# A decoder layer on one core: fewer unread products, the last group's spreads in banks of their own, and the first rows repeated by TensorE

## The chip, the core and the metric

The kernel runs on one core of a Trainium2 chip. Five engines work from instruction streams of their own and meet only at semaphores: TensorE (PE, matrix products into the eight banks of the accumulator memory, PSUM), VectorE (DVE, elementwise work, scans, reductions), ScalarE (ACT, functions and copies), GpSimd (POOL) and SyncE (SP, which here only issues transfers). The metric is the device time of one execution in microseconds (us), the median of several runs. TensorE's clock has two levels, 1.2 and 2.4 GHz; the profile gives the granted clock of a stretch as a share of the full one, 0.50 to 1.00.

## The reference

One layer over 8 sequences of 128 tokens with 256 channels, in three residual steps, each followed by a layer norm without weights:

```python
gates, values = split(x @ W.T + b)              # linear recurrence
h_t = sigmoid(gates_t) * h_{t-1} + tanh(values_t);           x = layernorm(x + h)
y_t = (e1*aa + e2*v_t) / (e1*bb + e2)           # wkv over the context v, running maximum
x = layernorm(x + y)
h = silu(x @ W_up.T + b_up) @ W_down.T + b_down # 256 -> 1024 -> 128
q = h @ W_q.T; sim = q . keys                   # 8 heads, 2 halves, 45 keys each
top 8 of each half, top 8 of their 64 sums      # 64 slots a token: an expert index below 2048
z = silu((h . down_embed[index]) * softmax(score))
x = layernorm(x + sum_slots z * up_embed[index])
```

The expert index is kept as a row number a (index // 16, 0 to 127) and a column number b (index % 16).

## The kernel before

**Tiling.** A group is two sequences (256 tokens), so there are four groups, 0 to 3. For each group the kernel does the mixers (recurrence, norm, wkv, norm) and then the experts. `one_round(experts, mixers, ahead)` is written once for each engine and interleaves the experts of one group with the middle of the next (`mixers`) and the start of the one after (`ahead`). Ahead of the first round stands a prologue of group 0, and behind the last round the experts of group 3 alone (below: the tail). Every order is written out by hand in each engine's stream; nothing is scheduled by a planner, and an engine that waits at a semaphore holds up all that stands behind it in its stream.

**Experts.** All products of h with down_embed are made as Z (`z`, `z_rest`; three bfloat16 parts, stored by ACT in `z`). The slot's row number a goes as bfloat16 numbers (`a16`) to DRAM (`a_scratch`) and comes back repeated over all 128 partitions into `oh_row`, in four quarters of 32 tokens (`rows` on SP, L334 and L340). DVE compares each quarter with the partition's number (`row(g, n)`, L894), which makes one-hot rows. `gather(g, n, piece)` on PE (192 products with 16 columns for a quarter's 32 tokens in two pieces of 96 each, half a quarter a piece) picks the row of Z; DVE picks the column (`gather` L902, `gather_sum` L908). `weigh` and `weigh1/weigh2` make the slot's weight, `wcols` (L929) the weighted one-hot columns. SP turns the one-hot rows by transposing transfers (`turn_rows`, L351), quarters 0 and 1 into a tile of their own, quarters 2 and 3 back over quarters 0 and 1 of `oh_row`, therefore only when all gathers of the group are done. `spread(g, n)`, n = 0 to 7, on PE makes the token's weight for each expert in two alternating banks, ACT copies it (`spread`, L570), PE turns it (`turn`, L1248, one bank), ACT stores it (`turned`, L574), and `outp` (L1267) and, for the second sequence of the group, `outp_rest` (L1199, in the next round) multiply it with up_embed. `slots` on PE (L1189) transposes column number and softmax weight.

**Unread products.** `filler(count, into)` on PE makes `count` products of 128x128 float32 that nobody reads. They stand in the prologue, and `outp_rest(-1, ...)` in round 0, where there is no group before, makes two of them for each product that it stands for, 32 in all. A wait for DVE's wkv step 5 of group 0 (the reciprocal, L792) stands ahead of the second prologue block of 20.

**Prologue.** On PE: 14 fillers, `attn(0)` (recurrence weights), 24 fillers, mean and variance of the first norm with 8 fillers between, `attn(1)`, 20 fillers, mean and variance of the second norm, `up(0)`, `score_weights` (W_q with the keys, 8 products), `down(0)`, `sim`, the z steps, `slots(0)`, `attn(2)`, 10 fillers, round 0.

In the profile every product made through the helper `mm` has line L1076, so tiles tell them apart: `mean_w,mean_w` (shown as `bank<-mean_w`) are the fillers, `xT,wa` attn, `y,mean_w` and `sq,mean_w` the norms, `oh_row` alone score_weights, `aa,wup` up, `wdn` down, `hT,deT` z, `Z,oh_row` gather, `wcol` spread. A float32 product shows as two records, so 14 fillers are x28.

## Time and profile before

| | us |
|---|---|
| median of 3 runs | 421.67 (420.84 to 421.97) |
| the profiled execution | 420.75 |
| its span in the trace | 418.8 |
| PE busy / DVE / ACT / POOL | 366.7 / 286.8 / 171.6 / 13.1 |
| PE's share of the chain that ended last | 65% |
| mean granted clock of TensorE | 0.902 |

The profiled execution is 1.95 us longer than its span (launch and end), and 0.9 us below the median. The prologue takes the span up to about 96 us, round 0 about 96 to 191, the tail 353 to 418.8.

### The profile page before, as it was taken

To read this page: it belongs to the slowest core of one execution; us is meant where nothing else is said; L and a number is where in the kernel's file an instruction comes from. 1 tells how busy PE (TensorE), PEld (TensorE's weight loads), DVE (VectorE), ACT (ScalarE), POOL (GpSimd) and SP (SyncE) were. 2 spreads that over 40 slices of the span, in tenths; PEclk is the share of its full clock that TensorE was granted. 3 is DMA by queue.
4 is the path that set the end of the run, shared out by engine and by line. 5 is a ranking of instruction groups with operands and counts; after the bars stand their busy time and mean duration, and the time that the engine had idled before them with its cause. 6 is when DMAs were issued, how large, how long until landed. Compare 5 with 4: busy or idle time off the path is not lost.

```text
span 418.8 us, 13277 instructions
## 1 busy us (share of the span) xinstructions
PE 366.7 (88%) x5824; PEld 319.7 (76%) x5824; DVE 286.8 (68%) x959; ACT 171.6 (41%) x329; POOL 13.1 (3%) x23
## 2 busy tenths in 40 slices
PE   8865892899999987899999988999998799998696
PEld 7845681668989866789898777888976688987585
DVE  2397568968543689879976899799759955277002
ACT  2352264670202344794014478920334596012510
POOL 8000001030000000000000000000000000000000
PEclk9966998796556995999999999999998899986999
DMA  7900000036740900066919000858290027928300
GB/s 261 353 32 25 27 1 0 2 136 271 116 116 2 202 4 27 1 264 157 195 30 216 8 3 1 336 106 170 47 183 4 2 89 317 163 70 116 90 2 25
DMA packets 76953, 43.64 MB, mean 104 GB/s; under 512 B 68960, under 2 KB 74080, under 8 KB 74592
## 3 DMA queue, kind: packets, MB, share of 16 engines
q1 hardware_dynamic: 75504, 42.00, 40.1%
q8 instruction: 46, 0.75, 0.7%
q10 hardware_dynamic: 1392, 0.80, 0.6%
q14 instruction: 11, 0.09, 0.1%
HBM read 24.83 MB, written 1.18 MB: 62 GB/s over the span
## 4 chain that ended last, share of the span: by engine, by line
PE 65%; DVE 16%; ACT 7%; issue 6%; DMA 4%; SPq 1%; POOL 0%; POOLq 0%; DVEq 0%
PE bank L1076 45%; PE bank L1267 8%; PE bank L1199 6%; PE bank L1248 4%; ACT Z L540 3%; DVE sidx L814 3%; DMA oh_row<-oh_row 2%; PE bank L1171 2%; DVE wcol L929 2%; DVE sval L809 2%; DVE rstd L726 1%; DMA oh_row<-a_scratch 1%; SPq L351 1%; ACT A L574 1%; PE bank L1263 1%
## 5 line engine op out<-in xcount | busy, mean ns | idle before, releaser
L1076 PEld LDWEIGHTS bank<-Z,oh_row 128*64 128x64 bf16 x3072 | 67.6, 129 | 9.9 <-issue 9.7
L1076 PE MATMUL bank<-Z,oh_row 128*64 128x16 bf16 x3072 | 71.4, 207 | 2.6 <-issue 1.7
L540 ACT CAST Z<-bank 128x512 bf16<-128x512 f32 x96 | 50.1, 605 | 6.5 <-PE bank L1076 5.5
L1076 PE MATMUL bank<-mean_w 128*128 128x128 f32 x232 | 39.6, 342 | 6.7 <-DVE scr L792 4.7
L1076 PE MATMUL bank<-hT,deT 128*128 128x256 f32 x128 | 36.4, 410 | 8.7 <-DVE sidx L814 8.7
L1076 PEld LDWEIGHTS bank<-mean_w 128*128 128x128 f32 x232 | 37.6, 252 | 7.6 <-issue 5.0
L1076 PEld LDWEIGHTS bank<-hT,deT 128*128 128x128 f32 x128 | 31.4, 306 | 12.2 <-issue 10.6
L1267 PE MATMUL bank<-ue,A 128*128 128x256 f32 x160 | 38.2, 389 | 0.0
L1267 PEld LDWEIGHTS bank<-ue,A 128*128 128x128 f32 x160 | 36.7, 307 | 0.7
L929 DVE TENSOR_TENSOR wcol<-oh_col,w 64x1536 bf16<-64x1536 bf16 x32 | 30.4, 949 | 2.3 <-PE bank L1076 1.9
L574 ACT COPY A<-bank 128x512 f32<-128x512 f32 x32 | 18.9, 592 | 31.4 <-PE bank L1248 31.4
L894 DVE TENSOR_SCALAR oh_row<-oh_row,row_id 128x4096 bf16<-128x4096 bf16 x16 | 20.1, 1284 | 15.0 <-DMA oh_row<-a_scratch 14.9
L1076 PE MATMUL bank<-oh_row,wcol 128*32 128x128 bf16 x768 | 19.3, 265 | 12.5 <-issue 8.8
L1076 PE MATMUL bank<-aa,wup 128*128 128x256 f32 x128 | 28.9, 381 | 1.5 <-DVE aa L728 1.5
L1076 PEld LDWEIGHTS bank<-oh_row,wcol 128*32 128x32 bf16 x768 | 16.7, 156 | 16.2 <-issue 12.9
L1076 PEld LDWEIGHTS bank<-aa,wup 128*128 128x128 f32 x128 | 23.9, 189 | 5.2 <-issue 1.8
L464 ACT ACTIVATE warm<-eps 128x1 f32<-128x1 f32 x8 | 1.6, 203 | 63.4 <-DVE aa L719 56.0
L1199 PE MATMUL bank<-ue,A 128*128 128x256 f32 x96 | 27.6, 420 | 0.0
L1248 PE MATMUL bank<-ident,AT 128*128 128x128 f32 x128 | 23.3, 311 | 2.7 <-ACT A L574 2.1
L1171 PE MATMUL bank<-Z,neg_ident 128*128 128x512 bf16 x64 | 20.5, 382 | 5.5 <-ACT Z L540 5.1
L809 DVE MAX8 sval<-bank 128x8 f32<-128x45 f32 x128 | 15.0, 195 | 15.0 <-issue 14.8
L726 DVE RECIPROCAL rstd<-rstd 128x256 f32<-128x256 f32 x8 | 14.0, 1751 | 16.2 <-ACT rstd L470 16.2
(159 smaller groups left out, 550.2 us busy)
## 6 DMA issues: line engine op xcount, KB each, us to landing
oh_row<-a_scratch SPq DMA_DIRECT2D x16, 1024.0 KB, 8.1
ue<-up_embed SPq DMA_DIRECT2D x1, 2048.0 KB, 12.5
xT<-xT_in SPq DMA_DIRECT2D x4, 256.0 KB, 3.0
vT<-ctxT_in SPq DMA_DIRECT2D x4, 256.0 KB, 3.7
wup<-W_upT SPq DMA_DIRECT2D x1, 1024.0 KB, 7.3
deT<-down_embed_T SPq DMA_DIRECT2D x1, 1024.0 KB, 7.1
out<-AT ACTq DMA_DIRECT2D x3, 256.0 KB, 5.6
wa<-attn_WT SPq DMA_DIRECT2D x1, 512.0 KB, 4.3
```

What stands on the lines that cost most here:

```text
L540: nc.scalar.copy(Z3[:, part, 2 * n:2 * n + 2, :].rearrange("p b t -> p (b t)"), ps_ring[n % 4][:, :]).then_inc(s_zpart[part], 1)
L574: nc.scalar.copy(A[:, :, :, n * BANKP:(n + 1) * BANKP].rearrange("p r b t -> p t r b"), ps_turn[:, :].rearrange("p (t r b) -> p t r b", t= ...
L726: (first_step, mix_step)[n](g, nc.vector.reciprocal(rstd[:, :], rstd[:, :]))
L809: last = nc.vector.max(sval[:, r, hf, h, :], ps[:, h * NK:(h + 1) * NK])
L814: last = nc.vector.max_index(sidx[:, r, hf, h, :], sval[:, r, hf, h, :], ps[:, h * NK:(h + 1) * NK])
L894: nc.vector.tensor_scalar(o, o, row_id[:, 0:1], None, ALU.is_equal).then_inc(s_ohr, 1)
L929: last = nc.vector.tensor_tensor(wcol[rows, n % 2, :, r * NB:(r + 1) * NB, :], oh_col[rows, :, c].unsqueeze(1).broadcast_to([SLOTS, 3, NB, ...
L1076: return nc.tensor.matmul(out_, lhsT, rhs, start=start, stop=stop)
L1171: nc.tensor.matmul(ps_ring[n % 4][:, :], neg_ident[:, :], Z3[:, part, 2 * n:2 * n + 2, :].rearrange("p b t -> p (b t)"), start=False, stop ...
L1199: last = nc.tensor.matmul(ps_out[1][:, 0:D], A[:, 1, b, :], ue[:, b, :], start=False, stop=b == NB - 1, skip_group_check=True)
L1248: last = nc.tensor.transpose(ps_turn[:, q * P:(q + 1) * P], AT[:, n % 2, q * P:(q + 1) * P], ident[:, :])
L1267: last = nc.tensor.matmul(ps_out[r][:, 0:D], A[:, r, b, :], ue[:, b, :], start=False, stop=b == NB - 1, skip_group_check=True)
```

## The change

1. Prologue: the filler blocks shrink from 14, 24, 8, 20, 8 and 10 to 9, 14, 7, 11, 7 and none. `score_weights` moves from behind `up(0)` to ahead of the block of 11, on PE and on ACT; the wait ahead of it is for wkv step 4 instead of 5; `attn(2)` moves on PE from ahead of round 0 to behind its first quarter of gathers.
2. Round 0: `outp_rest(-1, ...)` makes nothing.
3. Group 0, quarter 0 of the one-hot rows: PE repeats the row numbers of four tokens into a bank (`first_rows`, 8 times 4 products with a broadcast column of -identity, so the accumulator holds -a), DVE multiplies with -1 and compares from there into `oh_row`. The transfer of that quarter is left out. `gather(0, 0, 0)` waits for four of the eight compares, `gather(0, 0, 1)` for all. On DVE `row(0, 0)` goes, and wkv's last two operations of group 1 (which make y, `wkv_out`) move behind the three other quarters and `col(0)`.
4. All groups: the transfer of a16 to DRAM waits for `a16` itself (`s_a16`) instead of for the end of `choose4`; on ACT `choose2` stands behind `z_step(3)` instead of ahead of it.
5. Tail: the spreads of group 3 use banks 6 and 5 instead of 2 and 1, the odd quarters' selected columns a tile of their own, group 2's output a tile of its own (in x1), stored by sequence. Spreads 0 and 1 and a turn stand between the last gathers of quarter 3; `outp_rest(2)` is spread over six pieces (3, 3, 3, 3, 2, 2) instead of four; from spread 5 on, turn n-1 follows spread n, where it was turn n-2. Group 2's output norm is split by sequence and moved on DVE and ACT.

```diff
@@ PE, first rows (new)
+            def first_rows(i):
+                pe.wait_ge(s_a16, 1)
+                if i == 3:
+                    pe.wait_ge(s_zpart[2], 6 + BASE)
+                if i >= 4:
+                    pe.wait_ge(s_rowused, i - 3)
+                for j in range(ROWT):
+                    t = i * ROWT + j
+                    last = mm(ps_rows[i % 4][:, j * P:(j + 1) * P], neg_ident[:, t:t + 1].broadcast_to([P, P]), a16[:, :],
+                              True, True)
+                last.then_inc(s_rowps, 1)
@@ DVE, first rows (new)
+            def first_rows():
+                for i in range(QP // ROWT):
+                    dve.wait_ge(s_rowps, i + 1)
+                    nc.vector.tensor_scalar(oh_row[:, i * ROWT:(i + 1) * ROWT, :].rearrange("p t s -> p (t s)"),
+                                            ps_rows[i % 4][:, :], -1.0, row_id[:, 0:1], ALU.mult, ALU.is_equal
+                                            ).then_inc(s_ohr if i == QP // ROWT - 1 else s_rowused, 1)
@@ DVE, before round 0
             choose4(0)
+            first_rows()
             wkv2(1)
-            row(0, 0)
+            denominators(1)
             row(0, 1)
-            wkv3(1)
+            invert(1)
             row(0, 2)
             row(0, 3)
             col(0)
+            wkv_out(1)
@@ PE, outp_rest
-                if g < 0:
-                    filler(2 * count, ps_ring[2])
@@ PE, prologue
             pe.wait_ge(s_const, 1)
+            filler(9, ps_out[1])
+            attn(0)
             filler(14, ps_out[1])
-            attn(0)
-            filler(24, ps_out[1])
             mean(0, 0)
-            filler(8, ps_out[1])
+            filler(7, ps_out[1])
...
-            pe.wait_ge(s_wkv_step, 5)
-            filler(20, ps_out[1])
+            pe.wait_ge(s_wkv_step, 4)
+            score_weights()
+            filler(11, ps_ring[1])
             mean(0, 1)
-            filler(8, ps_out[1])
+            filler(7, ps_ring[1])
...
-            slots(0)
-            attn(2)
-            pe.wait_ge(s_zpart[2], NBANK + BASE)
-            filler(10, ps_ring[2])
+            for i in range(QP // ROWT):
+                first_rows(i)
+                if i == 3:
+                    slots(0)
@@ ACT, tail
-            out_stats(GROUPS - 2)
             silu_table()
             weigh(GROUPS - 1, 0)
-            store(GROUPS - 2)
-            weigh(GROUPS - 1, 1)
+            out_stats_last(GROUPS - 2, 0)
+            silu_table(1)
+            store_held(GROUPS - 2, 0)
             spread(GROUPS - 1, 0)
             spread(GROUPS - 1, 1)
-            for n in range(2, NBANK):
+            weigh(GROUPS - 1, 1)
+            turned(GROUPS - 1, 0)
+            spread(GROUPS - 1, 2)
+            turned(GROUPS - 1, 1)
+            spread(GROUPS - 1, 3)
+            out_stats_last(GROUPS - 2, 1)
+            store_held(GROUPS - 2, 1)
+            for n in range(4, NBANK):
                 turned(GROUPS - 1, n - 2)
                 spread(GROUPS - 1, n)
```

What PE's stream holds between the z steps and the up projection of round 0, before (`Z,neg_ident` is the last z product, `ident,bp` is slots, `xT,wa` attn(2), `mean_w` alone the fillers, `Z,oh_row` the gathers):

```order
L1171 MATMUL bank<-Z,neg_ident 128x512 x5
L1189 MATMUL bank<-ident,bp 128x128 x2
L1076 MATMUL bank<-xT,wa 128x256 x8
L1076 MATMUL bank<-mean_w 128x128 x10
L1076 MATMUL bank<-Z,oh_row 64x16 x96
L1076 MATMUL bank<-mean_w 128x128 x4
L1076 MATMUL bank<-Z,oh_row 64x16 x96
L1076 MATMUL bank<-mean_w 128x128 x4
```

And with the change (`a,neg_ident` are the repeated rows):

```order
L1221 MATMUL bank<-Z,neg_ident 128x512 x5
L1126 MATMUL bank<-a,neg_ident 128x128 x16
L1239 MATMUL bank<-ident,bp 128x128 x2
L1126 MATMUL bank<-a,neg_ident 128x128 x16
L1126 MATMUL bank<-Z,oh_row 64x16 x192
L1126 MATMUL bank<-xT,wa 128x256 x8
L1126 MATMUL bank<-Z,oh_row 64x16 x288
L1126 MATMUL bank<-y,mean_w 128x256 x2
L1126 MATMUL bank<-Z,oh_row 64x16 x192
L1126 MATMUL bank<-sq,mean_w 128x256 x2
```

The fillers are gone from between the gathers, sixteen and sixteen small products stand around slots, and attn(2) has moved behind two pieces of gathers.

On DVE between the last operation of `choose4` and the first column pick of round 0, before (`oh_row<-oh_row` are the compares, `scr` without more the wkv work of group 1, L792 the reciprocal):

```order
L874 TENSOR_TENSOR bp<-esc,esum 128x128
L781 TENSOR_TENSOR scr<-scr,vT 128x512
L784 SCALAR_TENSOR_TENSOR aa<-scr 128x512
L785 SCALAR_TENSOR_TENSOR bb<-scr 128x512
L894 TENSOR_SCALAR oh_row<-oh_row,row_id 128x4096 x2
L790 TENSOR_TENSOR scr<-scr,bb 128x512
L791 TENSOR_TENSOR scr<-scr 128x512
L792 RECIPROCAL scr<-scr 128x512
L799 TENSOR_TENSOR scr<-scr 128x512
L800 TENSOR_TENSOR y<-scr,x 128x512
L894 TENSOR_SCALAR oh_row<-oh_row,row_id 128x4096 x2
L885 TENSOR_TENSOR oh_col<-bT,iota_b 128x16x32 x4
```

And with the change:

```order
L911 TENSOR_TENSOR bp<-esc,esum 128x128
L931 TENSOR_SCALAR oh_row<-bank,row_id 128x512 x8
L809 TENSOR_TENSOR scr<-scr,vT 128x512
L812 SCALAR_TENSOR_TENSOR aa<-scr 128x512
L813 SCALAR_TENSOR_TENSOR bb<-scr 128x512
L818 TENSOR_TENSOR scr<-scr,bb 128x512
L819 TENSOR_TENSOR scr<-scr 128x512
L938 TENSOR_SCALAR oh_row<-oh_row,row_id 128x4096
L822 RECIPROCAL scr<-scr 128x512
L938 TENSOR_SCALAR oh_row<-oh_row,row_id 128x4096 x2
L922 TENSOR_TENSOR oh_col<-bT,iota_b 128x16x32 x4
L831 TENSOR_TENSOR scr<-scr 128x512
```

Eight compares out of PSUM stand ahead of the wkv work where one compare of a loaded quarter goes, and the operation that makes y (`y<-scr,x`) has moved behind the last three compares and `oh_col`.

PE's stream from the last output product of group 2 on, before (`ident,AT` are the turns, `ue,A` the output products):

```order
L1199 MATMUL bank<-ue,A 128x256 x4
L1076 MATMUL bank<-Z,oh_row 64x16 x384
L1076 MATMUL bank<-oh_rowT,wcol 32x128 x144
L1248 MATMUL bank<-ident,AT 128x128 x4
L1076 MATMUL bank<-oh_rowT,wcol 32x128 x48
L1248 MATMUL bank<-ident,AT 128x128 x4
L1076 MATMUL bank<-oh_row,wcol 32x128 x48
L1248 MATMUL bank<-ident,AT 128x128 x4
L1076 MATMUL bank<-oh_row,wcol 32x128 x48
L1248 MATMUL bank<-ident,AT 128x128 x4
```

And with the change:

```order
L1126 MATMUL bank<-Z,oh_row 64x16 x96
L1247 MATMUL bank<-ue,A 128x256 x2
L1126 MATMUL bank<-oh_rowT,wcol 32x128 x48
L1126 MATMUL bank<-Z,oh_row 64x16 x96
L1126 MATMUL bank<-oh_rowT,wcol 32x128 x48
L1313 MATMUL bank<-ident,AT 128x128 x4
L1126 MATMUL bank<-Z,oh_row 64x16 x96
L1126 MATMUL bank<-oh_rowT,wcol 32x128 x48
L1313 MATMUL bank<-ident,AT 128x128 x4
L1126 MATMUL bank<-oh_rowT,wcol 32x128 x48
L1313 MATMUL bank<-ident,AT 128x128 x8
L1126 MATMUL bank<-oh_row,wcol 32x128 x96
```

Two spreads and a turn have moved ahead of the last gather, and two turns stand in a row ahead of the spreads of the third turned quarter.

## Rows read from the trace of the kernel before

**Rows 1.** The page, chain that ended last by line: share of the span

```profile
PE bank L1076 45%; PE bank L1267 8%; PE bank L1199 6%; PE bank L1248 4%; ACT Z L540 3%; DVE sidx L814 3%; DMA oh_row<-oh_row 2%; PE bank L1171 2%; DVE wcol L929 2%; DVE sval L809 2%; DVE rstd L726 1%; DMA oh_row<-a_scratch 1%; SPq L351 1%; ACT A L574 1%; PE bank L1263 1%
```

**Rows 2.** PE in time, prologue: start, us, line, tiles, count, [idle <-releaser]

```profile
2.05 5.32 PE L1076 MATMUL bank<-mean_w 128*128 128x128 f32 x28 [2.05 <-POOL mean_w L399]
...
10.67 5.52 PE L1076 MATMUL bank<-mean_w 128*128 128x128 f32 x48
...
24.72 6.31 PE L1076 MATMUL bank<-xT,wa 128*128 128x256 f32 x16 [5.00 <-DMA xT<-xT_in]
35.68 6.89 PE L1076 MATMUL bank<-mean_w 128*128 128x128 f32 x40 [4.65 <-DVE scr L792]
...
57.14 1.91 PE L1076 MATMUL bank<-oh_row 128*128 128x90 f32 x16
```

**Rows 3.** DVE in time, prologue: the sums that make y of group 0

```profile
13.71 0.69 DVE L742 TENSOR_TENSOR y<-y,xT 128x512 f32<-128x512 f32 x1
...
38.35 0.69 DVE L800 TENSOR_TENSOR y<-scr,x 128x512 f32<-128x512 f32 x1
```

**Rows 4.** ACT in time, prologue

```profile
7.42 0.20 ACT L435 ACTIVATE w_neg<-decay 128x2 f32<-128x2 f32 x1 [3.48 <-DMA bup<-b_up]
...
9.23 0.84 ACT L447 ACTIVATE gates<-bank,ba_half 128x254 f32<-128x254 f32 x2 [1.51 <-PE bank L1076]
...
31.80 0.72 ACT L459 ACTIVATE gates<-gates,half 128x508 f32<-128x508 f32 x1
```

**Rows 5.** PE in time, end of z steps and round 0

```profile
88.96 0.39 PE L1171 MATMUL bank<-Z,neg_ident 128*128 128x512 bf16 x1 [0.59 <-ACT Z L540]
...
96.17 2.07 PE L1076 MATMUL bank<-Z,oh_row 128*64 128x16 bf16 x96 [0.92 <-DVE oh_row L894]
98.17 1.99 PE L1076 MATMUL bank<-mean_w 128*128 128x128 f32 x8
...
104.76 2.73 PE L1076 MATMUL bank<-Z,oh_row 128*64 128x16 bf16 x96
...
129.82 3.20 PE L1076 MATMUL bank<-mean_w 128*128 128x128 f32 x16
...
134.95 7.19 PE L1076 MATMUL bank<-aa,wup 128*128 128x256 f32 x32
```

**Rows 6.** DVE in time, before round 0, and an operation out of PSUM

```profile
87.77 0.29 DVE L874 TENSOR_TENSOR bp<-esc,esum 128x128 f32<-128x128 f32 x1
...
94.74 1.29 DVE L894 TENSOR_SCALAR oh_row<-oh_row,row_id 128x4096 bf16<-128x4096 bf16 x1 [3.70 <-DMA oh_row<-a_scratch]
97.41 1.29 DVE L894 TENSOR_SCALAR oh_row<-oh_row,row_id 128x4096 bf16<-128x4096 bf16 x1 [1.38 <-DMA oh_row<-a_scratch]
...
104.16 0.69 DVE L800 TENSOR_TENSOR y<-scr,x 128x512 f32<-128x512 f32 x1
...
371.11 1.00 DVE L947 TENSOR_SCALAR AT<-bank,mv,vo 128x256 f32<-128x256 f32 x2
```

**Rows 7.** Stretches: us, busy of PE, PEld, DVE, ACT, POOL, granted clock, DMA, GB/s

```profile
96.00:98.00 2.00, 1.83 (x93) 1.86 (x95) 0.62 (x2) 0.00 (x0) 0.00 (x0) 1.00 1.03 430
...
100.00:102.00 2.00, 2.00 (x73) 1.91 (x74) 1.97 (x2) 0.00 (x0) 0.00 (x0) 0.50 0.53 217
...
396.00:398.00 2.00, 0.63 (x4) 0.42 (x4) 0.00 (x0) 1.57 (x3) 0.00 (x0) 1.00 0.00 0
```

**Rows 8.** PE in time, tail

```profile
374.59 4.59 PE L1076 MATMUL bank<-Z,oh_row 128*64 128x16 bf16 x164 [0.77 <-issue]
...
392.76 1.00 PE L1076 MATMUL bank<-oh_row,wcol 128*32 128x128 bf16 x48 [1.73 <-DMA oh_row<-oh_row]
...
396.64 0.63 PE L1248 MATMUL bank<-ident,AT 128*128 128x128 f32 x4 [0.77 <-ACT A L574]
...
399.33 1.16 PE L1263 MATMUL bank<-ident,x2keep 128*128 128x128 f32 x8 [0.67 <-ACT A L574]
```

**Rows 9.** SP's transfer issues in time, tail

```profile
379.22 10.50 SPq L351 DMA_TRANSPOSE oh_row<-oh_row  x2
```

112 lines of the change are left out of this document (77 added, 35 removed).

## The prediction

> **What bounds the kernel.** I read the page's chain first: PE holds most of it, 45% by the one helper line [rows 1], so what counts is what PE is busy with and where PE itself waits. Then PE in time through the prologue [rows 2], the sums of DVE that it waits for [rows 3], ACT beside them [rows 4], PE and DVE from the z steps into round 0 [rows 5, 6], TensorE's granted clock [rows 7] and the tail [rows 8, 9]. The reader is to see three things. Ahead of both norms of the prologue PE is still at fillers when y has long been ready. In round 0 PE is never idle, but fillers of about 2.0 us stand between pieces of gathers, and the clock granted there is 0.50. In the tail PE waits for the transposing transfers, which start when the last gather ends.
>
> **Prologue, first norm.** 14 fillers take 5.32 us, 0.38 each [rows 2]; five fewer would let attn(0) start 1.9 us earlier. ACT can begin its tanh only behind the biases' scaling at about 7.7 (the exp at 7.42 and one more), and begins at 9.23 now [rows 4]: 1.5 us come through to y. y ends at 13.71 + 0.69 = 14.40 [rows 3], so at 12.9 with the change. The 24 fillers run from 10.67 to about 16.1, 0.22 each [rows 2]; attn(0) ends at about 9.1 with the change, and 14 fillers end at 12.2. The mean then waits for y: 12.9 against 16.1, a gain of 3.2 us. The filler that goes between mean and variance stood beside ACT's squares: nothing.
>
> **Prologue, second norm.** DVE works through its wkv 3.2 us earlier, so y, which ended at 38.35 + 0.69 = 39.04 [rows 3], ends at 35.8. Now the 20 fillers start at 35.68, with the clock down, and end at about 42.4 [rows 2]: 3.4 us behind y. With the change PE waits for ACT's gates, which end at 31.80 + 0.72 = 32.5 [rows 4]; they hang on attn(1), which waits for its x at 24.72 [rows 2], a transfer behind the bulk weights, so I leave both where they are. From 32.5: score_weights 1.91 us at full clock [rows 2], 11 fillers at 0.22 to 0.24 for 2.6, end 37.0. That is behind y (35.8), and the mean gains 42.4 - 37.0 = 5.4 us, the 3.2 of the first norm in it. If the clock has fallen by 32.5, both take twice as long, 4.5 us more, bounded by the 6.89 that 20 fillers took with it down [rows 2]; they then end at up to 41.5 and the gain is 0.9. If nothing but y counts it is 6.6. I take 5.4: PE is idle 1.5 us where it was 4.65.
>
> **score_weights.** It stands between up and down in PE's stream at 57.14 for 1.91 us [rows 2]; gone from there, down starts that much earlier, and ACT's two copies leave ACT's queue too. I take 1.8. Down's last products need ACT's last silu, about 1 us behind up, which six earlier products cover. **Sum of the prologue: 7.2 us** (2.7 to 8.4).
>
> **First rows and round 0.** All times in this part are those of the trace before, the 7.2 us not taken off. PE comes to the repeated rows only behind its last z product at 88.96 + 0.23, about 89.2 [rows 5], and DVE, whose stream holds the compares ahead of the wkv work, is done with the slots at 87.77 + 0.29 = 88.1 [rows 6] and waits for it until 89.6. The price of a compare out of PSUM with 512 elements is not in the trace. Two such operations with 256 elements take 1.00 us together [rows 6], so one takes 0.50: twice the elements cost no less than that and no more than twice as much, 0.50 to 1.00. Part of an operation is a fixed start, so I take less than the middle, 0.70. Eight: 5.7 us, to 95.3. The first four end at 92.5, and the gathers can start at 93.0 (96.17 before [rows 5]). DVE's batch in total: it loses its two waits for the transfers, 3.70 and 1.38, and a compare of 1.2 [rows 6], and gets 5.7 and the wait of 1.5: 0.9 us later at its end. y of group 1, now at 104.16 + 0.69 [rows 6], comes behind compares and columns at 110.
>
> PE before: the pieces, at 2.07 us with the clock at 1.00 and 2.73 at 0.50, and fillers, from 96.17 to 134.95 [rows 5, 7]. 32 fillers: five stretches of 2.07, one of 1.99 and one of 3.20, 15.5 us in all (the first and the last are shown [rows 5]). DVE's wait for PE hid nothing of it, so they were all in the path. With the change: two pieces 93.0 to 98.4 (2.73 each, the second bounded by the compares at 95.3), attn(2) in their midst with the clock down. Its price is that of attn(1), which also began with the clock down: 6.31 us against 3.6 with it up (half of 7.19 for the double number [rows 2, 5]). So 104.7. Then a piece at 2.05 and one at 2.5 to 109.2, one at 2.73 to 112.0, mean (y is there at 110) 1.9 to 113.9, two pieces to 119.3, variance 1.9 to 121.2, the norm behind it on ACT and DVE 3.2 to 124.4, the last piece beside it. Up starts at 124.4 instead of 134.95: 10.5 us. But up ran at 1.00 before, since the fillers at 129.82 had raised the clock (sixteen records in 3.20 us, where the eight at 98.17 took 1.99; 7.19 us for its 32 records [rows 5]); it now begins at 0.50 and pays the 2.7 us of attn(1)'s start. **Round 0: 7.8 us.** With the clock at 1.00 throughout it would be 16 (up at 119); with the compares at 1.00 us each, 2.4 less.
>
> The waits added: gather's first piece waits for four compares, behind it stands all of PE's stream; PE's fifth repeat waits for DVE's first compare, which is three compares ahead of use. The transfers of quarters 1 to 3 start 1.2 us earlier and DVE comes to quarter 1 only at about 99.8, where it had it at 97.41 before [rows 6]: they stay hidden. choose2 behind z_step(3) delays the exponentials by some 1.6 us, which only the softmax weights and slots need, later on: nothing, up to 0.5 either way in each of three rounds.
>
> The Trainium skill ("TensorE: Matmul & The Clock Gate", section "Why this matters for your kernels") advises keeping PE busy without gaps so that the clock stays up, which speaks against taking out fillers. Here the fillers stood between the gathers and the clock granted was 0.50 all the same [rows 7]; by the page the removal would cost what half clock costs, by the rows it costs that only in up. This is weighed as the slower rival below.
>
> **Tail.** Ahead of the last gather's end (379.2 [rows 8]) stand two spreads of 1.0 and a turn of 0.63 more [rows 8], 2.6 us; against it the wait of 0.77 goes and the third quarter no longer runs as one block with the clock down (4.59 for 164 records, 2.07 for 96 at full clock, about 1 us). Last gather: 1.0 later. The transfers are issued behind it, 10.50 us for the two [rows 9], and PE goes on 13.6 us after the gather's end, at 392.76 before [rows 8]. From there to the output products were 6.6 us, with four turns in a row with ACT's stores, 1.40 a pair (0.63 and 0.77 [rows 8]); now the turn of spread 4 is made while PE waits: 5.2. So -0.4 us, if the clock holds. But PE now has less to do while the transfers run: two turns stand behind ACT, whose queue holds the store of group 2's second half, and that waits for DVE's last weighted columns. If the clock falls there, spreads, turns and the first output products run at half: up to 2.7 for the start of dense products (as attn(1)) and about as much for spreads and turns, +5 in all. I take **+1.0 us**, nearer to the clock held or soon raised.
>
> The Trainium skill (same page, section "Part 4: PE-mode transpose") says that products in transpose mode do not count as PE activity for the clock. The trace disagrees: between 396 and 398 PE made nothing but a turn, and 1.00 was granted, also in the output products behind it [rows 7, 8]. By the page the tail would take the +5.
>
> **Sum.** 420.75 (the profiled execution; its span is 418.8) - 7.2 - 7.8 + 1.0 = 406.75. The median of the runs shown is 0.9 above that execution; I forecast 407.2.
>
> **Rivals.**
> 1. Round 0 stays at full clock, since attn(2) stands in its midst and carries it: 16 instead of 7.8, 399.0. For it: a piece of gathers began at 1.00 and kept it [rows 7]. Against it: it was gone by 100, with fillers between [rows 7], and behind attn(2) stand almost only gathers.
> 2. The clock falls where little is left to hold it: in the tail (+4 more) or at score_weights (+4.5): 411 to 412.
> 3. DVE becomes the bound: compares out of PSUM at 1.0 us, y 2.4 us later, mean, norm and up behind it: 409.6.
> 4. Slower: the clock stays at 0.50 from the gathers of round 0 through up, down, the z steps and the output products of that round, because no filler raises it. At up's rate of 7.19 us for 32 records [rows 5], up, the z steps and the output products (32 records each) and down (16) are 25 us of work at full clock, which half clock would double: 22.5 more than the 2.7 counted, 429.7. It decides from 14 us of such work at half clock on. Against it: attn(1) and the fillers at 35.68 began at half clock and were through in 6.31 and 6.89, not doubled.
> 5. The change doesn't do what it says: the tail's new order gives nothing and round 0 is held by DVE as before; only the prologue and a part are left, 412.
>
> **Chances.** Forecast 0.50, rival 1 0.16, rival 2 0.17, rivals 3 and 5 0.12, rival 4 0.05. The forecast's own range is 404 to 410. With rival 1 and most of 2, 3 and 5: 399.5 to 412.5, 0.8. A measurement of this kernel tells about 0.3% (1.3 us) from no change: faster 0.94, within 0.3% 0.02, slower 0.04.
>
> **What would show it.** The mean of the first norm at about 12.9 and of the second at about 37; score_weights at 32.5 for 1.9 us at a granted clock near 1.00; down right behind up. Compares of 0.7 us each, the first gather at 86 and up of round 0 at 117 in the new trace's time, with 0.50 granted between. The last gather 26 to 28 us behind the first of group 3, and 5 to 7 us between the last transfer and the output products. Wrong would be: a granted clock of 1.00 through round 0, or 0.50 through its up and down or through the tail's output products; PE waiting for y ahead of round 0's mean; compares near 1 us.

## The result and the profile of the changed kernel

415.62 us median (414.87 to 417.04) against 421.25: ratio 0.9871, 95% interval 0.9836 to 0.9906. The forecast was 407.2 with a range from 399.5 to 412.5. The direction was right; the gain was 5.6 us where 14 were expected. The profiled execution took 415.28 us, its span is 413.5. One kernel's executions scatter by some us (those of the kernel before lay between 416.4 and 423.9), those over 1.5% above its fastest are left out of the ratios but not of the medians, and the profiles of e4, e8 and e13 are of such executions.

From the profile's page: work per engine, the line on the gathers, and the queue that brings instructions:

```profile
PE 350.3 (85%) x5713; PEld 299.7 (72%) x5720; DVE 293.6 (71%) x967; ACT 174.0 (42%) x332; POOL 13.4 (3%) x23
q8 instruction: 45, 0.74, 0.7%
L1126 PE MATMUL bank<-Z,oh_row 128*64 128x16 bf16 x3072 | 71.0, 208 | 8.7 <-issue 8.4
```

TensorE's own waits in the gathers grew from 2.6 us to 8.7, and 8.4 of them are named issue: it waited for nothing that semaphores show. PE in time after the change (start, us, line, tiles, count, idle before):

```profile
13.01 1.10 PE L1126 MATMUL bank<-y,mean_w 128*128 128x256 f32 x4 [0.59 <-DVE y L770]
29.33 2.02 PE L1126 MATMUL bank<-oh_row 128*128 128x90 f32 x16 [1.54 <-ACT gates L476]
36.26 1.10 PE L1126 MATMUL bank<-y,mean_w 128*128 128x256 f32 x4 [2.41 <-DVE y L832]
...
81.06 0.39 PE L1221 MATMUL bank<-Z,neg_ident 128*128 128x512 bf16 x1 [0.59 <-ACT Z L561]
...
84.90 2.06 PE L1126 MATMUL bank<-Z,oh_row 128*64 128x16 bf16 x96
87.22 1.85 PE L1126 MATMUL bank<-Z,oh_row 128*64 128x16 bf16 x63 [0.26 <-DVE oh_row L931]
90.91 1.08 PE L1126 MATMUL bank<-Z,oh_row 128*64 128x16 bf16 x33 [1.83 <-issue]
91.91 6.33 PE L1126 MATMUL bank<-xT,wa 128*128 128x256 f32 x16
98.17 4.28 PE L1126 MATMUL bank<-Z,oh_row 128*64 128x16 bf16 x207
102.75 1.86 PE L1126 MATMUL bank<-Z,oh_row 128*64 128x16 bf16 x81 [0.29 <-issue]
104.53 2.07 PE L1126 MATMUL bank<-y,mean_w 128*128 128x256 f32 x4
106.54 1.29 PE L1126 MATMUL bank<-Z,oh_row 128*64 128x16 bf16 x42
109.41 3.59 PE L1126 MATMUL bank<-Z,oh_row 128*64 128x16 bf16 x128 [1.58 <-issue]
114.24 0.76 PE L1126 MATMUL bank<-Z,oh_row 128*64 128x16 bf16 x22 [1.23 <-issue]
...
120.17 9.31 PE L1126 MATMUL bank<-aa,wup 128*128 128x256 f32 x32 [0.51 <-DVE aa L756]
...
142.24 1.25 PE L1126 MATMUL bank<-oh_row,wcol 128*32 128x128 bf16 x48 [1.90 <-issue]
...
149.07 1.51 PE L1126 MATMUL bank<-oh_row,wcol 128*32 128x128 bf16 x48 [3.45 <-issue]
...
178.75 2.04 PE L1126 MATMUL bank<-Z,oh_row 128*64 128x16 bf16 x96
...
191.45 1.15 PE L1126 MATMUL bank<-Z,oh_row 128*64 128x16 bf16 x50
193.21 1.07 PE L1126 MATMUL bank<-Z,oh_row 128*64 128x16 bf16 x46 [0.61 <-issue]
...
198.52 0.62 PE L1126 MATMUL bank<-Z,oh_row 128*64 128x16 bf16 x23 [0.64 <-issue]
...
200.78 2.73 PE L1126 MATMUL bank<-Z,oh_row 128*64 128x16 bf16 x96
...
373.69 0.88 PE L1126 MATMUL bank<-Z,oh_row 128*64 128x16 bf16 x36 [0.63 <-issue]
...
377.77 1.09 PE L1313 MATMUL bank<-ident,AT 128*128 128x128 f32 x4 [2.27 <-ACT A L595]
...
384.47 1.09 PE L1313 MATMUL bank<-ident,AT 128*128 128x128 f32 x4 [3.12 <-ACT A L595]
...
388.83 1.01 PE L1126 MATMUL bank<-oh_row,wcol 128*32 128x128 bf16 x48
...
394.03 1.16 PE L1328 MATMUL bank<-ident,x2keep 128*128 128x128 f32 x8 [0.68 <-ACT A L595]
```

Read the prologue first: the last z product stands 7.9 us earlier than in [rows 5]. The first gather comes 11.3 us earlier, but up only 14.8 and down 12.65, where the forecast had 17.7 and 15.0. Then look at the idles named issue in the gathers. Between the one at 90.91 and the one at 102.75 stand 33 + 16 + 207 = 256 products, each with its weight load: 512 instructions. From there to 109.41 it is 81 + 4 + 42 = 127 products, and from there to 114.24 it is 128. Where the engine stops, it stops a multiple of 256 instructions behind the stop before. The profile's instruction queue says why: 45 transfers with 0.74 MB, 16 KB each, for 11,433 products and loads of TensorE (11,542 with its semaphore instructions), 256 a transfer. The instructions themselves are loaded in pages of 256 (from here on, a page is such a block), and a piece of gathers (192 instructions in 2.05 us) can run through them faster than they come. The transfers' own times bear this out: the page before the idle at 90.91 landed at 89.60, and in all the profiles together there are 117 idles named issue in gathers, each of which ended 1.2 to 1.7 us behind the end of such a transfer. Not every wait named issue is one of these: the spreads at 142.24 and 149.07 also waited, but the last page had landed 3.4 and 4.3 us before they started, and the kernel before had the same two waits (1.88 and 2.71 us).

By stage, as span time saved up to that point: 7.9 at the last z product; 12.65 at down of round 0; 12.1 at the first gather of round 1; 8.6 at up of round 1 (3.5 given back, with two idles and the clock down behind the second); 8.0 at the first gather of the last group; 5.3 at the end.

### The profile page after: what moved, and what is told of

Its sections match the earlier page's. It is cut to its first block, busy times and chain, and to the rows that moved or that the text cites. A ratio compares the mean times of both kernels' runs of the same rounds, so it can differ in the third digit from the quotient of the medians.

```text
span 413.5 us, 13073 instructions
## 1 busy us (share of the span) xinstructions
PE 350.3 (85%) x5713; PEld 299.7 (72%) x5720; DVE 293.6 (71%) x967; ACT 174.0 (42%) x332; POOL 13.4 (3%) x23
## 4 chain that ended last, share of the span: by engine, by line
PE 64%; DVE 16%; ACT 11%; issue 9%; POOL 0%; ACTq 0%; POOLq 0%; DVEq 0%
PE bank L1126 42%; PE bank L1332 8%; PE bank L1247 7%; ACT Z L561 6%; PE bank L1313 4%; DVE sidx L851 3%; DVE wcol L973 2%; DVE sval L846 2%; PE bank L1221 2%; ACT A L595 1%; DVE rstd L754 1%; DVE oh_row L931 1%; PE bank L1328 1%; DVE scr L822 1%; ACT L481 1%
## 5 line engine op out<-in xcount | busy, mean ns | idle before, releaser
L1126 PEld LDWEIGHTS bank<-Z,oh_row 128*64 128x64 bf16 x3072 | 66.5, 126 | 17.4 <-issue 17.2
L1126 PEld LDWEIGHTS bank<-hT,deT 128*128 128x128 f32 x128 | 31.6, 305 | 12.3 <-issue 10.6
L1332 PE MATMUL bank<-ue,A 128*128 128x256 f32 x160 | 38.2, 389 | 0.0
L1332 PEld LDWEIGHTS bank<-ue,A 128*128 128x128 f32 x160 | 36.7, 307 | 0.7
L1126 PE MATMUL bank<-aa,wup 128*128 128x256 f32 x128 | 31.0, 401 | 2.0 <-DVE aa L756 2.0
L595 ACT COPY A<-bank 128x512 f32<-128x512 f32 x32 | 18.9, 591 | 27.1 <-PE bank L1313 25.9
L1126 PEld LDWEIGHTS bank<-aa,wup 128*128 128x128 f32 x128 | 25.4, 201 | 6.4 <-issue 2.4
L1247 PE MATMUL bank<-ue,A 128*128 128x256 f32 x96 | 29.4, 437 | 0.0
L1126 PE MATMUL bank<-oh_row,wcol 128*32 128x128 bf16 x768 | 19.6, 267 | 10.5 <-issue 9.7
L591 ACT COPY AT<-bank 128x512 f32<-128x512 f32 x32 | 18.9, 591 | 21.6 <-PE bank L1126 17.7
L938 DVE TENSOR_SCALAR oh_row<-oh_row,row_id 128x4096 bf16<-128x4096 bf16 x15 | 18.8, 1285 | 9.1 <-DMA oh_row<-a_scratch 9.0
L1247 PEld LDWEIGHTS bank<-ue,A 128*128 128x128 f32 x96 | 23.3, 308 | 1.3
L1313 PEld LDWEIGHTS bank<-ident,AT 128*128 128x128 f32 x128 | 15.9, 158 | 11.3 <-issue 8.2
L1126 PE MATMUL bank<-xT,wa 128*128 128x256 f32 x64 | 18.9, 459 | 5.9 <-DMA xT<-xT_in 5.9
```

The lines of the kernel that those rows point to most:

```text
L591: nc.scalar.copy(AT[:, n % 2, :], pair_of(g, n)[:, :]).then_inc(s_at, 1)
L595: nc.scalar.copy(A[:, :, :, n * BANKP:(n + 1) * BANKP].rearrange("p r b t -> p t r b"), ps_turn[:, :].rearrange("p (t r b) -> p t r b", t= ...
L938: nc.vector.tensor_scalar(o, o, row_id[:, 0:1], None, ALU.is_equal).then_inc(s_ohr, 1)
L1126: return nc.tensor.matmul(out_, lhsT, rhs, start=start, stop=stop)
L1247: last = nc.tensor.matmul(ps_out[1][:, 0:D], A[:, 1, b, :], ue[:, b, :], start=False, stop=b == NB - 1, skip_group_check=True)
L1313: last = nc.tensor.transpose(ps_turn[:, q * P:(q + 1) * P], AT[:, n % 2, q * P:(q + 1) * P], ident[:, :])
```

## Experiments

**Four stretches.** Each kernel is read in one profile, to about 0.1 us, by four stretches: A from the first of the last z products of group 0 to up of group 1, B and C from first gather to up in rounds 1 and 2, D from the last group's first gather to the end. "First idle" is how many products of round 1 (gathers and ue, from the first gather) precede its first idle named issue, and its length. e6 has 14.1 us of its own ahead of A. The kernel before ran beside all of them at 421.4 to 422.2 us.

| kernel | us | ratio, 95% interval | A | B | C | D | first idle |
|---|---|---|---|---|---|---|---|
| before | 421.25 | | 49.3 | 27.4 | 27.4 | 65.7 | 476, 0.52 |
| changed | 415.62 | 0.9871 (0.984 to 0.991) | 42.5 | 30.9 | 28.0 | 68.4 | 450, 0.61 |
| e1 same again | 417.18 | 0.9878 (0.980 to 0.996) | 42.7 | 29.2 | 30.9 | 67.6 | 450, 0.82 |
| e2 old tail | 416.55 | 0.9887 (0.985 to 0.993) | 42.4 | 29.0 | 28.0 | 66.6 | 450, 0.56 |
| e3 gathers first | 424.04 | 1.0093 (1.005 to 1.014) | 41.9 | 32.4 | 29.1 | 75.0 | 450, 0.88 |
| e4 gathers dense | 422.96 | 1.0007 (0.997 to 1.005) | 42.9 | 29.2 | 32.4 | 71.7 | 450, 0.88 |
| e5 fillers back | 426.66 | 1.014 (1.004 to 1.024) | 44.6 | 35.9 | 31.6 | 68.5 | 386, 1.33 |
| e6 shifted by 128 | 435.19 | 1.0319 (1.022 to 1.042) | 39.4 | 32.8 | 36.8 | 67.8 | 386, 2.84 |
| e7 late transposes, round 0 | 414.87 | 0.9832 (0.973 to 0.993) | 39.1 | 29.3 | 28.1 | 69.8 | 450, 0.88 |
| e8 attn between | 416.94 | 0.9882 (0.977 to 0.999) | 43.1 | 31.0 | 30.7 | 71.4 | 450, 0.65 |
| e9 late transposes, all | 408.25 | 0.972 (0.962 to 0.982) | 38.5 | 26.6 | 26.8 | 68.1 | none |
| e10 hidden 64 | 414.17 | 0.9864 (0.973 to 1.000) | 38.7 | 29.6 | 28.5 | 66.6 | 418, 1.15 |
| e11 hidden 128 | 421.73 | 1.0041 (0.999 to 1.009) | 39.4 | 32.2 | 31.3 | 67.8 | 386, 1.96 |
| e12 hidden 192 | 414.02 | 0.9852 (0.980 to 0.990) | 40.0 | 27.1 | 27.3 | 72.0 | 354, 0.21 |
| e13 prologue, 40 too many | 418.96 | none (408.8 to 424.1) | 41.6 | 32.7 | 31.2 | 67.6 | 456, 0.55 |
| e14 no first rows | 416.62 | 0.9891 (0.983 to 0.995) | 39.5 | 30.9 | 30.9 | 67.7 | 452, 0.81 |
| e15 before, late transposes | 418.78 | 0.996 (0.991 to 1.001) | 49.3 | 26.8 | 26.8 | 68.0 | none |
| e16 late and 64 | 409.13 | 0.9801 (0.972 to 0.988) | 39.6 | 26.7 | 26.7 | 67.1 | none |
| e17 prologue, exact count | 407.77 | 0.9725 (0.964 to 0.982) | 40.6 | 27.4 | 27.3 | 67.2 | 476, 0.53 |
| e18 late, no first rows | 407.37 | 0.9657 (0.958 to 0.974) | 37.2 | 26.7 | 26.7 | 71.2 | none |

**Theories.** I: TensorE outruns the loading of its instructions where gathers follow each other; the idle sits at a page boundary, and the granted clock falls behind it. A: only the clock. B: the transposing transfers hold up the loading. C: the loss in round 1 was chance.

**e1, the changed kernel again.** No edit.

> The changed kernel once more, unchanged. If the 3.4 us that round 1 gave back after the change (two idles named issue at 193 and 198 us, the granted clock at 0.50 from 199.6 to 206.5 us, the gather at 200.78 at 2.73 us) belong to the program, they stand in this execution at the same places: up of group 2 at about 209.7 us and a time of 415 to 416 us. If they were chance (rival C), up of group 2 stands at about 206 us here and the time near 412 us.

The idle stood at product 450 again, round 1 took 29.2 us and round 2 30.9. Not chance as to place; which of the two rounds loses the clock varies (413.2 to 419.0 us over four executions), so C holds for the size of a single round's loss only.

**e2, the tail as before.** PE's order, for instance (ACT, DVE and banks likewise):

```diff
+            for n in range(NQ):
+                for piece in range(PIECES):
+                    gather(GROUPS - 1, n, piece)
+                    if n < 2:
+                        outp_rest(GROUPS - 2, 4 * (n * PIECES + piece), 4)
...
```

> The changed kernel with the order, the banks and the deferred output norms of the last group as before the change; prologue and round 0 as changed. The two traces put the cost of the new tail at 2.7 us (65.7 us from the first gather of the last group to the end before, 68.4 after). If that is its own cost: about 412.9 us. If a tail that starts earlier is longer whatever its order (the rival): 415 to 416 us, no change.

D is 66.6 us against 68.4 and 67.6, the time not measurably different. Over all profiles D is 65.7 to 68.0, on average 67.0, in the five with the old tail, and 66.6 to 72.0, on average 68.8, in the thirteen with the new one (without e3 and e4): by these single profiles the new tail costs about 2 us, within what the executions scatter.

**e3 and e4, all gathers of the last group first.**

```diff
-            for n in range(2):
+            for n in range(NQ):
                 for piece in range(PIECES):
                     gather(GROUPS - 1, n, piece)
-                    outp_rest(GROUPS - 2, 3 * (n * PIECES + piece), 3)
...
+                    outp_rest(GROUPS - 2, n * PIECES + piece, 1)   # e4: none here
+            outp_rest(GROUPS - 2, 8, 8)                            # e4: (0, 16)
...
-            gather(GROUPS - 1, 3, 0)
...
-            gather(GROUPS - 1, 3, 1)
```

> The changed kernel with another order of TensorE's work in the last group: all eight gather pieces first with one product with ue between two pieces, then the other nine products, then the spreads 0 to 3 with their turns. Banks as in the change. The changed kernel's last gather ends at 374.6 us and its two transposes land 10.7 us later, with TensorE idle for 2.27 and 3.12 us. If the last gather's end sets the tail: gathers end at about 345.1 + 8 x 2.05 + 7 x 0.52 + 1.4 of issue = 366.5 us, the transposes land at 377.2, TensorE has 4.7 + 6.6 us of work up to 377.8, and the time is 7 to 8 us shorter, about 408 us. If the chain of VectorE and ScalarE behind the spreads sets it (rival): 2 to 3 us shorter at most, about 413 us.

> As the run with gathers first, but with no product at all between the eight pieces of gathers. Theory I (TensorE runs out of loaded instructions where gathers follow each other, 192 instructions in 2.05 us): idles named issue of about 4 to 6 us in total in the gathers instead of 1.4, gathers end at 345.1 + 16.4 + 5 = 366.5 us, time as in the run before it or up to 1 us longer, about 408 to 409 us. Rival B (such idles come only where transposes or repeated rows load the DMA engines, as in round 0): no more idles than in the changed kernel, gathers end at about 362.9 us, time about 407 to 408 us. Rival A (only the clock): no idles named issue, but gathers at 2.73 us a piece.

Both lost 6 to 8 us. PE in the tail of e3:

```profile
356.44 1.34 PE L1126 MATMUL bank<-Z,oh_row 128*64 128x16 bf16 x59
359.80 0.93 PE L1126 MATMUL bank<-Z,oh_row 128*64 128x16 bf16 x37 [2.02 <-issue]
...
373.69 2.73 PE L1126 MATMUL bank<-Z,oh_row 128*64 128x16 bf16 x96
```

Fewer products between pieces, and the engine ran dry for 2.02 us; behind it the pieces took up to 2.73 instead of 2.05 us. Idles named issue in the last group's gathers: 2.25 us in e3, where 1.4 were expected as in the changed kernel, and 4.1 us in e4, where 4 to 6 were. Both expectations missed what follows: the clock went to 0.50, and the last gather of e3 ended at 376.4 instead of 366.5.

**e5 to e8, what moves the idles of round 0.** 

```diff
+                if g < 0:                                      # e5, in outp_rest
+                    filler(2 * count, ps_ring[2])
...
+            for _ in range(32):                                    # e6, ahead of all
+                mm(ps_out[1][:, 0:16], mean_w[:, :], mean_w[:, 0:16], True, True)
             filler(9, ps_out[1])
...
                     sp.wait_ge(s_ohr, g * NQ + NQ)                 # turn_rows, n < 2
+                    if first_group(g):                             # e7
+                        sp.wait_ge(s_g, NQ + BASE)
...
+                        if first_group(experts) and n * PIECES + piece > 0:   # e8
+                            attn(2, range(n * PIECES + piece - 1, n * PIECES + piece))
...
```

> The changed kernel with the fillers of before put back behind each gather piece of round 0 (4 or 8 unread products of 128 columns in each of the seven places). Theory I (TensorE outruns the loading of its instructions): the five idles named issue in round 0 (4.9 us) go to under 1 us in total; the fillers take 10 us of TensorE (38.8 us from the first gather to up before the change, less 35.3 - 6.3 after), so that up comes about 5 us later, and the time is 418 to 421 us. Rival B (the idles come from the DMA engines' load by the transposes and repeated rows): idles stay at 4 to 5 us, time about 424 us.

> The changed kernel with 32 unread products of 16 columns (32 products and 32 weight loads, 64 instructions) ahead of everything on TensorE, in the time in which it waits for the first weights. Theory I: the idles named issue come where TensorE's count of instructions reaches a multiple of 256 (plus a constant), so in the gathers each stands 64 instructions earlier than in the changed kernel: the first one at the very end of piece 1 or its start and not 63 records into piece 2, the others likewise, and counted from the program's start at 960, 1472, 1728, 1984 records as before. Rival B or any cause that belongs to the work (a wait, a transfer, a bank): at the same instruction of the same piece, so at counts 64 higher. The time is the same within 1 us, 415 to 418 us, either way.

> The changed kernel with the transposing transfers of quarters 0 and 1 of the first group issued only when all gathers of round 0 have been done (about 119 us instead of 100). Rival B (the transposes on the DMA engines hold up the loading of instructions): idles named issue after 100 us in round 0 go from 3.1 us to under 1 us and up comes 2 to 3 us earlier. Theory I: they stay at 3 to 5 us. Either way spread 0 waits for the transposes (119 + 10 = 129 us, the end of down is at about 134, so it is hidden) and the spreads 4 to 7 for those of quarters 2 and 3, now last in the queue at about 140 us: time between 415 and 422 us.

> The changed kernel with the eight products of attn(2) (6.3 us in one block at 91.9 us) dealt out in four parts behind the second, third, fourth and fifth gather piece of round 0. Theory I: 1.6 us of products with few instructions behind each piece give the loading time, so the 3.1 us of idles after 100 us go to about 1 us, and the time is 2 us shorter, about 414 us. Rival A (only the granted clock counts): the same work at the same clock, no change, 416 to 417 us.

e6 was more than I wrote: a float32 product is two passes with two loads, so 128 instructions, and they took 14.1 us, not hidden. The question was answered all the same: the work's first idle of round 1 moved from product 450 to 386, 64 products with their loads, exactly the 128 instructions. What belongs to the work would have stayed. e5 also carries 128 more and has its idle at 386 too; four fillers behind a piece did not remove the idles of round 0 (2.05, 0.66, 1.37 us), against theory I's number. In both, B and C together became 67.5 and 69.6 us, against 58.9 and 60.1 in the two profiles of the changed kernel, though nothing in those rounds was edited.

e5 answers another question too, what the 32 fillers of round 0 cost. The first gather of round 1, in e5 and, with the prologue's part alone and all fillers kept, in e17 (below):

```profile
180.86 2.04 PE L1126 MATMUL bank<-Z,oh_row 128*64 128x16 bf16 x96
...
176.44 2.04 PE L1076 MATMUL bank<-Z,oh_row 128*64 128x16 bf16 x96
```

In the two profiles of the changed kernel it begins at 178.75 and 182.10. From the first of the last z products to there it is 100.0 us in e5, 101.0 and 100.8 in the changed kernel, 95.9 in e17 and 105.2 before: taking the fillers out of round 0 saved nothing that can be measured, and what e5 loses it loses behind that point, where it carries 128 instructions more.

e7 shows B true as well: the idles behind 100 us in round 0 fell from 3.1 us to 0.4, and A from 42.5 to 39.1. So the rate of the gathers opens the gap and the transposes widen it. e8 had 2.7 us of idles in round 0 instead of 4.9, and gained nothing (416.94 us; its profile is of an execution of 423.96): with the clock at 0.50 each part of attn(2) took 2.07 us and each piece 2.73, here in PE's rows.

```profile
104.89 2.07 PE L1126 MATMUL bank<-xT,wa 128*128 128x256 f32 x4
106.89 2.73 PE L1126 MATMUL bank<-Z,oh_row 128*64 128x16 bf16 x96
```

**e9, the late transposes in three groups.**

```diff
                     sp.wait_ge(s_ohr, g * NQ + NQ)                 # turn_rows, n < 2
+                    if isinstance(g, int) and g < GROUPS - 1:
+                        sp.wait_ge(s_g, g * NQ + NQ + BASE)
```

> The changed kernel with the transposing transfers of quarters 0 and 1 issued only behind the last gather in the first three groups (in the run before this one: in the first group alone, where the stretch from the first gather to up fell from 35.3 to 31.9 us). If the transposes delay the loading of instruction pages in rounds 1 and 2 as in round 0: the idles named issue there (1.25 and 0.6 us) go, the clock does not fall at 199 us, up of group 2 comes 29 us after the first gather of round 1 (30.9 in the changed kernel) and the time is 411 to 413 us. If the spreads 4 to 7 then wait for the later transposes (two pairs of 10.6 us behind the last gather, so 21 us behind it): 2 us lost in each of rounds 1 and 2, 416 to 418 us.

The stretch B (start and end; busy PE, PEld, DVE, ACT, POOL; granted clock, DMA share, GB/s), changed kernel:

```profile
178.80:209.70 30.90, 29.65 (x809) 26.27 (x808) 24.34 (x34) 3.48 (x8) 0.00 (x0) 0.89 0.45 80
```

and with late transposes, with the two issues on SP's queue and a spread behind them:

```profile
177.50:204.10 26.60, 26.60 (x809) 24.38 (x808) 23.77 (x32) 3.44 (x7) 0.00 (x0) 1.00 0.01 4
...
204.30 10.75 SPq L370 DMA_TRANSPOSE oh_rowT<-oh_row  x2
215.78 10.56 SPq L370 DMA_TRANSPOSE oh_row<-oh_row  x2
...
226.60 1.02 PE L1128 MATMUL bank<-oh_row,wcol 128*32 128x128 bf16 x48
```

The same 809 products without one idle, clock 1.00, DMA share 0.01 instead of 0.45. A boundary is the product at which a multiple of 256 instructions, counted from an idle, is passed. Page transfers started 0.9 and 1.0 us behind it (those at 188.2 and 192.1 us), in the changed kernel 2.3 and 2.65 us (191.0 and 195.9 us). Nothing is paid for it: spreads 4 and 5 read the second pair of transposes right when it lands. 408.25 us, better than either expectation.

**e10 to e12, boundaries moved at no cost.** 32, 64 or 96 unread bf16 products (two instructions each) in the 9 us in which PE waits ahead of the first z.

```diff
             sim(0, 1)
+            for _ in range(32):                                    # 64 in e11, 96 in e12
+                mm(ps_out[1][:, 0:16], neg_ident[:, :], neg_ident[:, 0:16], True, True)
```

> The changed kernel with 32 unread bf16 products of 16 columns (64 instructions with their weight loads) in the 9 us in which TensorE waits ahead of the first z. Nothing of it is on the path. Theory I: the time depends on where the page boundaries (each 256 instructions) fall in the stretches of gathers, so the time moves by more than 2 us against the changed kernel's 416 us, in a direction that theory I alone does not give. Otherwise: 415 to 417 us, or 1 us less, since the first z products run at a clock that has not fallen.

> The same with 64 products, 128 instructions: half a page. In the two runs whose instruction count ahead of round 1 was 128 higher the stretch from up of group 1 to the end was 298.7 and 303.1 us, against 293.3, 293.2 and 292.7 where it was not. Theory I: here too, with no cost of its own ahead of round 0, that stretch is 298 to 303 us, with one idle of 1.5 to 3 us in the gathers of round 1 and one in round 2, and the time is 421 to 426 us. If those two runs were longer for another reason (fillers in round 0, a later start): 415 to 417 us.

> The same with 96 products, 192 instructions. Theory I: the time lies apart from that of 64 and 128 instructions, and the idles named issue stand at record counts that differ from the changed kernel's by multiples of 256, 192 instructions away in the work. Otherwise 415 to 417 us as the others.

Three kernels that differ by work nobody waits for: 414.2, 421.7 and 414.0 us. The idle moved to 418, 386 and 354: 32, 64 and 96 products. PE in round 1 of e11,

```profile
188.14 1.88 PE L1126 MATMUL bank<-Z,oh_row 128*64 128x16 bf16 x86
191.98 0.44 PE L1126 MATMUL bank<-Z,oh_row 128*64 128x16 bf16 x10 [1.96 <-issue]
...
194.36 2.73 PE L1126 MATMUL bank<-Z,oh_row 128*64 128x16 bf16 x96
```

and of e12:

```profile
188.98 1.01 PE L1126 MATMUL bank<-Z,oh_row 128*64 128x16 bf16 x42 [0.21 <-issue]
...
191.11 2.07 PE L1126 MATMUL bank<-Z,oh_row 128*64 128x16 bf16 x96
```

An idle of 1.96 us took the clock with it, one of 0.21 did not. A round has 11 pages exactly (between the first idles of rounds 1 and 2 of the changed kernel stand 2,814 records of TensorE, its semaphore instructions counted, and 11 times 256 is 2,816), so a boundary that lies badly does so in each round.

**e13 and e17, the prologue's part alone.** The kernel before with these edits, and hidden products as above: 72 in e13, meant to equal the instructions removed but 40 instructions too many, and 52 in e17, the exact number.

```diff
+            filler(9, ps_out[1])
+            attn(0)
             filler(14, ps_out[1])
-            attn(0)
-            filler(24, ps_out[1])
...
-            pe.wait_ge(s_wkv_step, 5)
-            filler(20, ps_out[1])
+            pe.wait_ge(s_wkv_step, 4)
+            score_weights()
+            filler(11, ps_ring[1])
```

> The kernel before with the prologue's part of the change alone (fewer unread products, score_weights ahead of the second norm), and 72 unread bf16 products of 16 columns (144 instructions, as many as the removed ones had) in the 9 us wait ahead of the first z, so that the page boundaries lie where they lay. If the prologue's gain is kept to the end when boundaries don't move: 421.6 - 7.2 to 7.9 = 413.5 to 414.5 us. If rounds give it back whatever the boundaries (rival): 417 to 419 us.

> The kernel before with the prologue's part alone and 52 unread bf16 products (104 instructions, just as many as the 26 fillers that the prologue part takes away) ahead of the first z. The earlier run of this had 72 products, that is 40 instructions too many, and rounds 1 and 2 took 32.7 and 31.2 us from the first gather to up. If the page boundaries set that: 27 to 28 us each here, and the time is 8 us below that run's 419 us, 410 to 412 us. If the rounds take longer because the prologue is shorter: 31 to 33 us each again and 417 to 419 us.

Forty unread instructions: 419 against 407.8 us, and 416.7 against 405.6 in the profiled spans. (e13's ten runs lie between 408.8 and 424.1 us, nine of them at 415.0 or more, so it has no interval; what is said of it rests on its stretches.) In e13 the idle stands 20 products earlier than before the change and the clock goes down with it, PE in round 1:

```profile
190.62 1.29 PE L1076 MATMUL bank<-Z,oh_row 128*64 128x16 bf16 x56
192.46 0.96 PE L1076 MATMUL bank<-Z,oh_row 128*64 128x16 bf16 x40 [0.55 <-issue]
...
196.49 2.73 PE L1076 MATMUL bank<-Z,oh_row 128*64 128x16 bf16 x96
```

In e17 B and C are those of before to 0.1 us. Round 0, untouched, also gained: 40.6 instead of 49.3 us, because its pieces ran at clock 1.00, 2.04 to 2.25 us with fillers of 1.16:

```profile
93.16 2.06 PE L1076 MATMUL bank<-Z,oh_row 128*64 128x16 bf16 x96
95.15 1.16 PE L1076 MATMUL bank<-mean_w 128*128 128x128 f32 x8
...
110.30 0.24 PE L1076 MATMUL bank<-Z,oh_row 128*64 128x16 bf16 x3 [1.67 <-issue]
...
111.56 2.73 PE L1076 MATMUL bank<-Z,oh_row 128*64 128x16 bf16 x96
```

The wait of 0.92 us ahead of the first gather, behind which the clock fell in [rows 5, 7], is gone here; why the rows come in time was not isolated. e12, the whole change at the old count but for 16 instructions, has B and C like e17 and still takes 414.0 us against 407.8; of the 6.2 us between the two profiled spans (411.8 and 405.6) 4.9 lie in D and 1.6 ahead of round 1. So even with the boundaries nearly alike, the rest of the change gave nothing on top of the prologue's part.

**e14 and e18, without the first-rows part.** Quarter 0 through HBM as before and attn(2) ahead of the gathers, all else as changed. e18 adds the late transposes.

```diff
+            for _ in range(12):       # ahead of the first z: 24 instructions, to keep the count
+                mm(ps_out[1][:, 0:16], neg_ident[:, :], neg_ident[:, 0:16], True, True)
...
-            for i in range(QP // ROWT):
-                first_rows(i)
-                if i == 3:
-                    slots(0)
+            slots(0)
+            attn(2)
+            pe.wait_ge(s_zpart[2], NBANK + BASE)
+            filler(10, ps_ring[2])
```

> The changed kernel with the first rows of group 0 as before (written to HBM and read back, attn(2) ahead of the gathers, 10 fillers), still without fillers between gathers, with 12 unread bf16 products (24 instructions) ahead of the first z so that boundaries behind round 0 lie as in the changed kernel. If the first-rows part gave the 4.75 us that the traces show: 4 to 5 us above the changed kernel, 420 to 421 us. By the forecast's term (10.5 us for the earlier rows, less what the fillers' removal gives alone): 6 us or more above, 422 to 423 us. Under theory I the gathers, with transposes beside them from the start, stall here too, 4 to 6 us of issue in round 0.

> The changed kernel with the late transposes in the first three groups, but without the first-rows part (rows of quarter 0 through HBM, attn(2) ahead of the gathers). With the first rows on TensorE and late transposes the time was 408.25 us. If the first-rows part gives its 4.75 us once the stalls are gone: 412 to 413 us here. If attn(2), moved behind the first quarter's gathers, only takes the place of the wait that it hid before, the part gives nothing or costs: 405 to 408 us.

A was 39.5 us without the part and 42.5 with it; with late transposes 37.2 and 38.5. The times do not differ measurably either way (416.6 to 415.6 and 417.2; 407.4 to 408.25). No gain of the first rows on TensorE can be measured: attn(2) had stood in the wait for them.

**e15 and e16.** The edit of e9 on the kernel before, and the edits of e9 and e10 together on the changed one.

> The kernel before with the transposes of quarters 0 and 1 behind the last gather in the first three groups. Rounds 1 and 2 had only one idle of 0.5 us there, and round 0 none, thanks to fillers and to where the boundaries lay: theory I with its contention gives 0.5 to 2 us, 419.5 to 421 us. If the late transposes help by something else (DMA, clock), they give here what they gave the changed kernel, 8 us: 413 to 414 us.

> The changed kernel with the late transposes in the first three groups and the 64 hidden instructions. With late transposes rounds 1 and 2 had no idle named issue left (26.6 and 26.8 us from first gather to up against 30.9 and 28.0), so only round 0 and the tail can gain: the tail took 66.6 us with the 64 instructions against 68.1 without. Expected 406.5 to 408 us; if the two don't add, 408 to 410 us.

e15: late transposes help the kernel before by 2.6 us at the median, with an interval that just reaches 1; it had few idles to lose. e16: the two don't add, since late transposes leave no idle that a boundary could place in rounds 1 and 2.

## Why the prediction was wrong, step by step

Against its own sum the profiled span is 8.7 us too long (404.8 expected, 413.5).

- **Prologue, -7.2: -7.9 in that execution.** First mean at 13.01 (12.9 expected), second at 36.26 (37), score_weights 2.02 us at full clock, down behind up. One correction by the other profiles: in 15 of the 16 with this prologue and no products ahead of it the last z products begin at 80.0 to 81.3 us, in e14 at 77.5, in the one read here at 77.7, and before the change at 85.6. As a rule the step is worth about 5 us, since the clock is down for one stretch more (0.57 granted from 44 to 48 us in e1, for instance).
- **Compares, 0.70 each: 0.67.** DVE's row after the change; the first gather at 84.90 (86 expected), attn(2) 6.33 us (6.3).

```profile
81.72 5.36 DVE L931 TENSOR_SCALAR oh_row<-bank,row_id 128x512 bf16<-128x512 f32 x8 [1.54 <-PE bank L1126]
```

- **Round 0, -7.8: -4.75. This step failed.** I gave each piece of gathers its busy time, 2.05 to 2.73 us, and asked only what semaphores it waits for. Without fillers between, the pieces stopped for their own instructions: 4.9 us. Where the transposes came late, A was 38.5 and 39.1 us; the forecast's own figure is 49.3 - 10.5 = 38.8. Up paid 2.1 us for its start at half clock, where 2.7 were forecast. That the sum comes out without the transposes is in part luck, since 2.4 and 3.0 us of stalls are still in those two, and what it was credited to was wrong: the first rows gave nothing (e14, e18), and the fillers' price of 15.5 us was for the most part that of a clock at 0.50. With the fillers in place the clock stood at 1.00 for most of round 0 in e17, and taking them out saved nothing up to round 1 (e5).
- **Rounds 0 to 2 otherwise, for which the sum has no term (the waits added were put at nothing, up to 0.5 either way a round): +4.6 us. This step failed too.** The change takes 68 float32 fillers away (272 instructions) and adds 32 bf16 products (64): 208 fewer ahead of round 1. That is not a multiple of 256, so every later boundary lies elsewhere: the idle at product 450 instead of 476, 27.4 us of round 1 become 30.9. e12, whose 192 instructions undo it but for 16, has 27.1 and 27.3.
- **Tail, +1.0: +2.7.** This term was too small. The last gather ends 29.5 us behind the first of its group (26.1 before, 26 to 28 expected), which is 3.4 us more; three idles (1.4 us) are part of it. From there to the end it is 0.7 us less, 0.4 expected, although the clock was at 0.50 from 377 to 387 us while PE waited 2.27 and 3.12 us for ACT: it was back ahead of the output products. From the first spread of the last turned quarter (388.83) to them it is 5.2 us, as expected. e2 puts the whole term within the scatter. The prediction's "The trace disagrees" on products in transpose mode says more than its row does: a clock that stayed up through 0.63 us of turns, behind spreads, does not tell whether turns count, and no run isolates it.
- **Rivals.** None named this. Rivals 2 and 5 (411 to 412) came nearest in time. The tail half of rival 2 happened in part: the clock fell there, but was back ahead of the output products. Rival 5 was right that the change would give little beyond the prologue, but not in its reason, DVE holding round 0. Rival 4, the clock down through a round, did not happen.

The Trainium skill ("Runtime: NRT & Kernel Launch", section "Instruction fetch mechanics") says that instructions come in 16 KiB blocks of 256, the next fetched while the current one runs. The trace agrees: 0.74 MB in 45 transfers, and idles a multiple of 256 instructions apart, to 2. It also says that crossing a block costs "one DMA tail-bump, mostly hidden". By count that holds here, since 10 of the 45 pages of the changed kernel stopped its gathers; by price it does not: 0.2 to 3.2 us in all the runs where the engine stops, and more for the clock behind it (round 1 of e11 took 5.1 us longer than that of e12, with 1.96 of idle instead of 0.21).
